# At the end of a cross-network loop, ScalarE shows the operands of the last layer 2 before it keeps the result of the step in front

## The edit

In the last pass (s = 32) `keep_relu2(30)` is no longer issued first but after the pass's `show_x(2, 31)` and `show_s(2, 31)`, ahead of `keep_relu2(31)`. All other passes are as they were.

```diff
             for s in range(1, STEPS + 1):
-                if s >= 2:
+                if 2 <= s < STEPS:
                     keep_relu2(s - 2)
                 if s + 1 < STEPS:
                     show_partner(s + 1)
...
                 if s + 1 < STEPS:
                     show_s(1, s + 1, (2, s - 1))
+            keep_relu2(STEPS - 2)
             keep_relu2(STEPS - 1)
```

## What the kernel has to compute

```python
e = jnp.stack([tbl_0[ids[:, 0]], ..., tbl_31[ids[:, 31]]], axis=1)   # (2048, 32, 16)
x0 = xk = e
for W in (W0, W1, W2):                                               # 64 outputs each
    xk = relu(einsum('bmd,bhd,mhk->bkd', x0, xk, W))
    outs.append(jnp.sum(xk, axis=2))
z = jnp.concatenate(outs, axis=1)
h = jnp.concatenate([z, dense_ctx], axis=1)                          # (2048, 208)
h = jnp.maximum(h @ W_top1 + b_top1, 0.0)                            # 512
h = jnp.maximum(h @ W_top2 + b_top2, 0.0)                            # 256
y = h @ W_top3
```

## Baseline

| what | value |
|---|---|
| time, median of 3 runs | 1264.49 us (1263.85 to 1266.36) |
| profiled execution: its time, its span | 1264.11 us, 1262.3 us |
| TensorE matmuls (PE) busy | 1145.2 us, 91% |
| VectorE (DVE) busy | 1111.7 us, 88% |
| ScalarE (ACT) busy | 843.7 us, 67% |
| GpSimd (POOL) busy | 917.1 us, 73% |
| GpSimd's product of layer 2 (L403, 128x4096), mean of 32 | 8,966 ns |

### Profiler output for the unedited kernel

How to read it: one execution, slowest core, us unless ns; L and a number is a source line. 1 busy time by engine, 2 the same in 40 slices (tenths; PEclk the granted TensorE clock), 3 DMA queues, 4 the chain that set the end, 5 groups by cost and what they waited for, 6 DMA issues and landing times.

```text
span 1262.3 us, 14286 instructions
## 1 busy us (share of the span) xinstructions
PE 1145.2 (91%) x5056; PEld 367.9 (29%) x5056; DVE 1111.7 (88%) x521; ACT 843.7 (67%) x894; POOL 917.1 (73%) x582
## 2 busy tenths in 40 slices
PE   0496989999999999999999999999999999999898
PEld 0321222322222232323322232323332232223243
DVE  0394979999899999999999999999999999999800
ACT  0475748686677677686767676777877676766342
POOL 7786788788888878887888878887888785444200
PEclk9997999999999999999999999999999999999999
DMA  2434364452537464553635473645535363633100
GB/s 50 135 120 140 132 190 155 146 183 79 152 140 203 146 189 157 146 197 99 183 105 177 140 205 141 193 156 145 198 109 170 106 180 135 205 136 109 41 6 1
DMA packets 88497, 176.68 MB, mean 140 GB/s; under 512 B 20741, under 2 KB 67589, under 8 KB 72281
## 3 DMA queue, kind: packets, MB, share of 16 engines
q1 hardware_dynamic: 72040, 171.53, 40.2%
q0 software_dynamic: 16384, 4.23, 4.2%
HBM read 156.28 MB, written 19.41 MB: 139 GB/s over the span
## 4 chain that ended last, share of the span: by engine, by line
DVE 34%; issue 15%; DMA 13%; PE 7%; ACT 3%; SPq 1%; DVEq 0%; ACTq 0%
DVE slot L446 30%; DMA rep_b<-rows_dram 13%; PE acc L522 3%; DVE z L456 2%; PE s_ps L613 1%; DVE z L463 1%; ACT s_sb L686 1%; ACT x_sb L674 1%; SPq L240 1%; PE x_ps L613 1%; PE tr L613 1%; SPq L262 1%; PE tr L603 0%; PE tr L605 0%; PE x_ps L605 0%
## 5 line engine op out<-in xcount | busy, mean ns | idle before, releaser
L522 PE MATMUL acc<-slot,w_sb 128*64 128x512 f32 x3840 | 873.1, 600 | 42.7 <-DVE slot L446 42.5
L382 POOL DMA_INDIRECT emb<-in_tbl,ids_sb x512 | 484.5, 946 | 152.8 <-issue 147.0
L522 PEld LDWEIGHTS acc<-slot,w_sb 128*64 128x64 f32 x3840 | 261.6, 137 | 643.0 <-issue 428.8
L403 POOL TENSOR_TENSOR pool_prod<-s_sb,rep_b 128x4096 f32<-128x4096 f32 x32 | 286.9, 8966 | 100.0 <-PE acc L522 79.1
L446 DVE TENSOR_TENSOR slot<-x_ps,rep_a 128x2048 f32<-128x2048 f32 x128 | 286.6, 2279 | 8.6 <-ACT x_ps L695 8.5
L446 DVE TENSOR_TENSOR slot<-x_ps,rep_b 128x2048 f32<-128x2048 f32 x128 | 286.4, 2277 | 0.0
L686 ACT ACTIVATE s_sb<-x_sb 32x1024 f32<-32x1024 f32 x256 | 270.1, 1055 | 5.0 <-ACT x_sb L674 0.8
L446 DVE TENSOR_TENSOR slot<-s_ps,rep_a 128x2048 f32<-128x2048 f32 x98 | 220.5, 2277 | 5.3 <-ACT squares L659 4.9
L522 PE MATMUL acc<-pool_prod,w_sb 128*64 128x512 f32 x768 | 176.3, 594 | 2.3 <-POOL pool_prod L403 2.3
L674 ACT ACTIVATE x_sb<-acc 64x512 f32<-64x512 f32 x256 | 151.2, 591 | 34.4 <-PE acc L522 31.5
L446 DVE TENSOR_TENSOR slot<-tr,rep_a 128x2048 f32<-128x2048 f32 x62 | 138.8, 2278 | 30.0 <-ACT tr L647 22.1
(11 more groups left out here) (61 smaller groups left out, 259.2 us busy)
## 6 DMA issues: line engine op xcount, KB each, us to landing
rep_b<-rows_dram SPq DMA_DIRECT2D x64, 1024.0 KB, 6.7
rep_a<-rows_dram SPq DMA_DIRECT2D x62, 1024.0 KB, 8.3
rows_dram<-x0t SPq DMA_DIRECT2D x128, 128.0 KB, 2.4
partner<-rows_dram SPq DMA_DIRECT2D x480, 32.0 KB
emb<-in_tbl,ids_sb POOLq DMA_INDIRECT x512
w_sb<-in_W SPq DMA_DIRECT2D x2, 512.0 KB
rows_dram<-x0t SPq DMA_DIRECT2D x32, 32.0 KB, 1.9
z_dram<-z SPq DMA_DIRECT2D x16, 64.0 KB
```

The source lines that it names most:

```text
L382: nc.gpsimd.indirect_dma_start(emb[i % 2][:, m, :], None, tables[m][:, :], bass.IndirectOffsetOnAxis(ap=ids_sb[:, i % IDS, m:m + 1], axis= ...
L403: nc.gpsimd.tensor_tensor(pool_prod[layer][:, :, :, :], s_sb[layer][:, :, :].unsqueeze(2).broadcast_to([P, 2, n, CH]), rep_tiles(s, t, n), ...
L522: last = nc.tensor.matmul(bank[H * c:H * c + H, :], weight, moving[:, c, :], start=start, stop=stop)
```

## Expected

TensorE was taken to bound the loop's end, fed late in the last layer 2. Of VectorE's 3.74 us wait, GpSimd's product and 64 matmuls let 2.2 us reach the end: 1262.3 us, range 1260.6 to 1264.4 us.

## Measured

The edit hardly moved the run time (-0.2%).

| what | before | after |
|---|---|---|
| time, median of 20 runs | 1265.91 us (1263.5 to 1268.54) | 1263.22 us (1260.62 to 1265.86) |
| ratio, with its 95% interval | | 0.998 [0.9973, 0.9988], about 2.5 us less (1.5 to 3.4) |
| profiled execution: its time, its span | 1264.11 us, 1262.3 us | 1265.86 us, 1264.1 us |

What follows compares the result with a forecast made beforehand.

Steps and rivals of the forecast that it cites:

- The main cause: Ahead of the last layer 2: ScalarE's late showing of x idles VectorE 3.74 us; the change removes that wait.
- Only a part of the 3.74 us reaches the end, since TensorE must wait for GpSimd's product.: Last layer 2: TensorE takes GpSimd's product first, ending at 1183.60 us whatever ScalarE shows; 2.2 us reach the end.
- 64 matmuls, at 10.47 us for 48 that is 13.96 us: Last layer 2, TensorE after GpSimd's product: 64 matmuls take 13.96 us, ending the layer about 1197.6 instead of 1199.84 us.
- The rival named in the forecast: Last layer 2: GpSimd's product grows by 2.2 us or more beside busy VectorE, giving 1264.5 to 1265 us; called unlikely.

## Afterwards

### Why the prediction held in its time, and where it missed

The forecast was 1262.3 us, 2.2 us less than the 1264.49 us of three runs, in a range of 1260.6 to 1264.4 us. In the comparison of 20 runs the changed kernel took 1263.22 us against 1265.91 us, ratio 0.998 [0.9973, 0.9988], about 2.5 us less. The time lies in the range and the direction is right. That it came so near is in part luck: in two more comparisons the same kernel gained about 0.9 and 0.4 us, less than forecast, and its medians of 1265.14 and 1265.10 us lay above the range. Also, the kernel before came out 1.4 us higher in 20 runs than in the three that the forecast started from.

**The main cause** of the gain that the traces show: in the old order ScalarE showed x of the last step only after it had kept the result of the step in front, for which it first had to wait for TensorE. VectorE stood idle for 3.74 us ahead of the last layer 2 because of it. In the new order it starts without a wait. This was read rightly. With 2.2 us of ScalarE work more in front of the old showing, VectorE's wait grew by 2.25 us and the time from a fixed point of VectorE's program to the end of the last layer 2 grew by 2.25 us, from 34.47 to 36.72 us (ratio 1.0017 [1.0008, 1.0026]). With x alone moved ahead and s left behind, that stretch was 34.04 us, as with the full change (34.06 us); its time, ratio 0.9994 [0.9984, 1.0003], can't be told from no gain.

**Only a part of the 3.74 us reaches the end, since TensorE must wait for GpSimd's product.** This was right too. Without that last product and its 16 matmuls the new order gave the whole, a stretch of 30.64 us (ratio 0.9974 [0.9964, 0.9985]), and the old order nothing (1.0003 [0.9993, 1.0013]).

**"64 matmuls, at 10.47 us for 48 that is 13.96 us": this step missed.** In the profile of the changed kernel the 64 took 15.65 us. Behind TensorE's 2.33 us of idle time the granted clock went from 1.00 to 0.50, from 2.4 to 1.2 GHz, for some 3 us, and the 16 matmuls on GpSimd's product took 5.35 us instead of 3.65 us. The forecast had priced them at the rate of a busy TensorE and had not asked what stands between its wait and that rate. In all three profiles of the changed kernel, and in that with x alone moved, the clock fell there, so that the stretch shrank by 0.4 us and not by 2.2 us. The evidence is the changed kernel with 1.9 us of thrown-away matmuls in the idle time: in its one profile the wait was 0.55 us, the clock stayed at 1.00, the 64 matmuls took 13.95 us and the stretch was 32.29 us, 2.2 us under before as forecast. Its ratio was 0.9983 [0.9974, 0.9993], against 0.9997 [0.9987, 1.0008] for the changed kernel on the same chip; the two intervals overlap, so the times agree with the traces but don't prove them. That VectorE now works beside TensorE is not the reason, since it was busy all through those 3.65 us as well. The Trainium skill (TensorE: Matmul & The Clock Gate, Part 1: The HAM clock gate) has a gate with two states, 1.2 and 2.4 GHz, set by how busy the array has been; the trace agrees, with 1.00 in the work ahead of the idle time of 2.33 us and 0.50 shortly behind it.

**Why such a fall would cost little in the old order:** there VectorE paced the slots, 2.2 us for each against TensorE's 1.75 us. By an estimate from these rows, the 16 matmuls at the low clock would have ended near 1183.75 + 5.35 = 1189.1 us and the six slots 10.5 us later, at 1199.6 us, still ahead of the 1199.84 us at which the layer ended; no run shows this case. In the kernel before, the clock stayed at 1.00 behind the same wait of 2.30 us. Where it did fall in the old order, in the kernel without GpSimd's product behind 5.56 us of idle time, the stretch was only 0.4 us longer. The new order takes VectorE's slack away, and so a low clock counts in full.

**The rival named in the forecast,** that GpSimd's product grows beside a busy VectorE, did not come: 8.92 us before, 8.95 us after.

**What stays open.** The trace shows 0.4 us less with the low clock and 2.2 us without; the first 20 runs gave 2.5 us (1.5 to 3.4), and the same kernel on two other occasions 0.9 us (ratio 0.9993 [0.9984, 1.0002]) and 0.4 us (0.9997 [0.9987, 1.0008]), neither clear of zero. The first 20 runs included executions with a higher mean granted clock than the two others had: the five fastest, 1260.62 to 1262.12 us, had 0.990 to 0.992, the five slowest 0.985 or 0.986, and the two others had at most 0.989. That says little of the last wait: a fall of some 3 us to 0.50 lowers the mean over 1264 us by about 0.001 (an estimate), less than these differences. In the two profiles, with 0.990 before and 0.986 after, the larger part of the difference lies in the first 360 us (0.97 against 0.96), which the change doesn't touch. For the 20 executions of the kernel before no clock is on record. Nor is it settled why the clock fell behind 2.31 to 2.35 us of idle time in the four profiles with the new order and held behind 2.30 us in two with the old. So the gain of 2.5 us is measured, its size is not fully explained, and the forecast's time was nearer than its reasoning earned.

### What to carry to other kernels

An operand that a busy engine waits for should be issued ahead of a result that nobody wants yet; in a fixed order of instructions an early wait holds back everything behind it. When one wait is taken off, price the rest of the chain to the next limit (here another engine's product: 3.74 us of wait gave 2.2 us at best), and ask at which clock TensorE runs behind its remaining idle time. Two traces of a long kernel are best compared from a common instruction just ahead of the change: the spans here differed by 1.8 us in the wrong direction, the stretches of the four profiles with the new order and the low clock lay within 0.04 us of each other.

### What the runs showed of the hardware

- An idle time of TensorE as short as 2.3 us, between long runs of dense work at a clock of 1.00, was followed in four profiles by a clock of 0.50 for some 3 us, in which 16 matmul records took 5.35 us instead of 3.65 us; in two others with 2.30 us it was not. With 0.55 us (one profile), and with 1.73 us in the new order without GpSimd's last product, it stayed at 1.00.
- Nine matmuls of 128x64 by 128x512 (f32) into the same 64 partitions left 18 records that started 0.43 us apart, 0.86 us for each matmul; four as two pairs onto both halves of a bank took 1.89 us, 0.47 us for each. The clock was at 1.00 in both. A filling has to be priced by rows that use the array in the same way.
- In the ten profiled executions, of eight kernels on more than one chip, the first 1165 us varied by some 4 us (VectorE's fixed point lay between 1165.37 and 1169.42 us), with not one instruction changed there.
